# One row less of lag, and another order of the steps, in a pipelined attention pass over edges

## The edit

All steps behind `compare` move one row closer to it, and the order in the loops is another. ScalarE does `flatten(r - 1)` ahead of `negate(r + 2)`, and `power` and `weigh` stand at r - 5, not r - 6. TensorE goes from `attend(r - 2)`, `add_slots(r - 7)`, `flip(r)` to `attend(r - 1)`, `flip(r)`, `add_slots(r - 6)`. VectorE goes from `take(r - 3)`, `compare(r)`, `carry_on(r - 8)` to `compare(r)`, `take(r - 2)`, `carry_on(r - 7)`, and `score` comes one round earlier. `turned` has two places, not three. Each loop has one round less. The operations themselves, their sizes and the other rings are the same.

```diff
-        turned = ph.sb("turned", [P, 3, max(by_pe, 1), K, P])
+        turned = ph.sb("turned", [P, 2, max(by_pe, 1), K, P])
@@ scalar
                 def flatten(r):
                     act.wait_ge(flipped, r + 1)
-                    if r >= 3:
-                        act.wait_ge(attended, r - 2)
-                    act.activation(turned[:, r % 3].rearrange("p h k e -> p (h k e)"), psum_m[:, 0:K * by_pe * P],
+                    if r >= 2:
+                        act.wait_ge(attended, r - 1)
+                    act.activation(turned[:, r % 2].rearrange("p h k e -> p (h k e)"), psum_m[:, 0:K * by_pe * P],
                                    ACT.Copy).then_inc(flat_ready, 1)
                 negate(0)
                 negate(1)
-                for r in range(R + 6):
+                for r in range(R + 5):
+                    if by_pe and 1 <= r <= R:
+                        flatten(r - 1)
                     if r + 2 < R:
                         negate(r + 2)
-                    if by_pe and 1 <= r <= R:
-                        flatten(r - 1)
-                    c = (r - 6) // CH
-                    if r >= 6 and (r - 6) % CH == 0:
+                    c = (r - 5) // CH
+                    if r >= 5 and (r - 5) % CH == 0:
                         power(c, *chunks[c])
-                    if r >= 6:
-                        weigh(r - 6)
+                    if r >= 5:
+                        weigh(r - 5)
@@ tensor
-                            last = pe.matmul(psum_e[:, at:at + 1], turned[:, r % 3, h, k, :],
+                            last = pe.matmul(psum_e[:, at:at + 1], turned[:, r % 2, h, k, :],
-                for r in range(R + 7):
-                    if by_pe and 2 <= r <= R + 1:
-                        attend(r - 2)
-                    if r >= 7:
-                        add_slots(r - 7)
+                for r in range(R + 6):
+                    if by_pe and 1 <= r <= R:
+                        attend(r - 1)
                     if by_pe and r < R:
                         flip(r)
+                    if r >= 6:
+                        add_slots(r - 6)
@@ vector
-                for r in range(R + 8):
-                    if by_pe and 3 <= r <= R + 2:
-                        take(r - 3)
+                for r in range(R + 7):
                     if r < R:
                         compare(r)
-                    if r >= 8:
-                        v.drain()
-                        carry_on(r - 8)
-                    c = (r - 2) // CH - 1
-                    if r >= CH + 2 and (r - 2) % CH == 0 and c < len(chunks):
+                    if by_pe and 2 <= r <= R + 1:
+                        take(r - 2)
+                    if r >= 7:
+                        v.drain()
+                        carry_on(r - 7)
+                    c = (r - 1) // CH - 1
+                    if r >= CH + 1 and (r - 1) % CH == 0 and c < len(chunks):
                         score(c, *chunks[c])
```

## The program it belongs to

```python
def gatv2_conv(x, src, dst, Wl, Wr, att, bias, heads, ch, concat):
    n = x.shape[0]
    xl = (x @ Wl).reshape(n, heads, ch)
    xr = (x @ Wr).reshape(n, heads, ch)
    g = xl[src] + xr[dst]
    e = jnp.einsum('ehc,hc->eh', jax.nn.leaky_relu(g, NEG), att)
    e_max = jax.ops.segment_max(e, dst, num_segments=n)
    p = jnp.exp(e - e_max[dst])
    denom = jax.ops.segment_sum(p, dst, num_segments=n)
    alpha = p / denom[dst]
    out = jax.ops.segment_sum(alpha[:, :, None] * xl[src], dst, num_segments=n)
    ...
h = jax.nn.relu(gatv2_conv(x, src, dst, W1l, W1r, a1, b1, HEADS, HID, True))   # 4 heads of 128
return gatv2_conv(h, src, dst, W2l, W2r, a2, b2, 1, OUT, False)                # 1 head of 256
```

## Where the time went without the edit

| | |
|---|---|
| median of 3 runs | 9559.5 us (9554.85 to 9559.56) |
| the profiled execution | 9554.85 us, span 9553.1 us |
| four-head pass of `joint_rows` | first gather at 6532.5 us, last copy of the state at about 7663.7 us |
| its last compare (the 221st row) ends | about 7641.2 us |
| one-head pass | last compare starts at 8782.7 us, last write of state at about 8799 us |
| engines busy, whole span | PE 59%, PEld 45%, DVE 56%, ACT 32%, POOL 52% |

### Its profile

How to read it: one execution, slowest core, us unless ns; L and a number is a source line. 1 busy time by engine, 2 the same in 40 slices (tenths; PEclk the granted TensorE clock), 3 DMA queues, 4 the chain that set the end, 5 groups by cost and what they waited for, 6 DMA issues and landing times. The chain is left out here.

```text
span 9553.1 us, 104386 instructions
## 1 busy us (share of the span) xinstructions
PE 5614.4 (59%) x22765; PEld 4321.9 (45%) x22765; DVE 5320.3 (56%) x14840; ACT 3080.2 (32%) x9163; POOL 5007.7 (52%) x5076
## 2 busy tenths in 40 slices
PE   1332663582565477766666634786878854555496
PEld 0332442472343354444444433675666643323485
DVE  8664667583787521122212344457888857777332
ACT  1001882011000133323233246334777712332121
POOL 0775772465773027757757557204666526776201
PEclk9998776685776676677777755798888875555698
DMA  1221662452552025545545411006777634554254
GB/s 58 52 50 42 159 160 59 126 163 75 154 158 84 17 72 157 153 141 157 151 143 157 138 14 13 20 26 181 212 212 211 199 111 122 136 134 123 97 184 146
DMA packets 754712, 1138.54 MB, mean 119 GB/s; under 512 B 179239, under 2 KB 569050, under 8 KB 753850
## 3 DMA queue, kind: packets, MB, share of 16 engines
q0 software_dynamic: 245568, 612.79, 24.5%
q1 hardware_dynamic: 508666, 520.67, 17.1%
HBM read 798.04 MB, written 334.92 MB: 119 GB/s over the span
## 5 line engine op out<-in xcount | busy, mean ns | idle before, releaser
L635 POOL DMA_INDIRECT G<-l_mixed,src_main x1326 | 1255.9, 947 | 776.3 <-POOLq L68 373.1
L658 PE MATMUL psum<-weighed,ident 128*128 128x256 f32 x2652 | 1108.4, 561 | 529.4 <-ACT weighed L647 527.0
L771 PE MATMUL psum<-weighed,ident 128*128 128x260 f32 (+2 forms) x2380 | 850.9, 516 | 770.3 <-DVE state L836 347.8
L986 PE MATMUL psum_s<-weighed,ident 128*128 128x258 f32 (+1 forms) x2652 | 1006.6, 534 | 439.3 <-ACT weighed L938 437.1
L658 PEld LDWEIGHTS psum<-weighed,ident 128*128 128x128 f32 x2652 | 649.4, 269 | 978.1 <-ACT weighed L647 888.2
L771 PEld LDWEIGHTS psum<-weighed,ident 128*128 128x128 f32 x2380 | 606.3, 289 | 1014.5 <-issue 393.8
L680 DVE SCALAR_TENSOR_TENSOR state<-state,cont_main,psum 128x256 f32<-128x256 f32 x660 | 317.2, 481 | 1315.8 <-PE psum L658 1315.8
L903 POOL DMA_INDIRECT G<-l_left,src_main x884 | 851.1, 963 | 269.4 <-issue 269.4
L739 POOL DMA_INDIRECT G<-l_source,src_main x884 | 840.1, 950 | 280.9 <-issue 241.6
L986 PEld LDWEIGHTS psum_s<-weighed,ident 128*128 128x128 f32 x2652 | 647.0, 261 | 699.3 <-ACT weighed L938 595.5
L647 ACT ACTIVATE weighed<-G,weight_main 128x256 f32<-128x256 f32 x1326 | 601.0, 500 | 1092.0 <-DMA G<-l_mixed,src_main 1092.0
(11 more groups left out here) (435 smaller groups left out, 11612.5 us busy)
## 6 DMA issues: line engine op xcount, KB each, us to landing
run<-state SPq DMA_DIRECT2D x663, 128.0 KB, 1.9
run<-state SPq DMA_DIRECT2D x442, 129.0 KB, 3.4
w1s<-in_L_ffn_w SPq DMA_DIRECT2D x32, 1024.0 KB, 7.8
w2s<-in_L_ffn_w SPq DMA_DIRECT2D x32, 1024.0 KB
run<-state SPq DMA_DIRECT2D x221, 132.0 KB
run<-state SPq DMA_DIRECT2D x221, 130.0 KB
run<-state SPq DMA_DIRECT2D x221, 128.5 KB, 2.2
rows_i<-in_dst_rows SPq DMA_DIRECT2D x56, 448.0 KB, 4.6
```

Of the source, the lines that this page charges most:

```text
L635: pool.indirect_dma_start(out=G[:, r % RING, k, :], out_offset=None, in_=e.source, in_offset=bass.IndirectOffsetOnAxis(ap=g.src[:, r * K + ...
L658: last = pe.matmul(psum[:, r % WR, 0:F], C.ident[:], weighed[:, r % WR, k, :], start=(k == 0), stop=(k == K - 1))
L771: last = pe.matmul(psum[:, r % PB, 0:W], C.ident[:], weighed[:, r % WR, k, :], start=(k == 0), stop=(k == K - 1))
L986: last = pe.matmul(psum_s[:, r % 2, part, 0:w], C.ident[:], weighed[:, r % WR, k, part * w:(part + 1) * w], start=(k == 0), stop=(k == K - 1))
```

## A guess before measuring

VectorE was taken to bound the steady four-head pass and GpSimd's gathers the one-head pass. The sum was 9559.5 - 5 (shorter tails) + 1 (filling gain against small new VectorE waits) = about 9556 us, 8 times in 10 between 9543 and 9578.

## On the chip

The edit cost 1.5% of the run time.

The kernel took 9705.15 us (median of 4 runs, 9700.28 to 9709.96) against 9559.53 us before: ratio 1.0153, 95% interval 1.0135 to 1.0171, 146 us slower.

A forecast was written before the change was run, and what follows sets the result against it.

The forecast's parts named there:

- VectorE's small copy, moved behind the compare: Four-head pass: the copy goes behind the compare and ahead of a drain; taken as neutral, with no time in the sum.
- TensorE and ScalarE were said to have room: Steady four-head pass: busy 719.5 and 641.4 of 900 us, against 784.7 for VectorE, the bound.
- The rival of the prediction: Four-head pass: sums behind transposes delay state updates in scoreless rows, 0.5 us per chunk, 37 us, 9593 us; slower overall 0.17.
- The one-head pass was said to be bound by GpSimd's gathers: One-head pass: gathers and the time between them fill 700.5 of 700 us; no order of other engines makes it faster.
- One round fewer in each loop: Tails of both passes: eight rounds of 2.75 and 2.25 us each, one fewer per pass, about 5 us gained together.

## Looking back

### Why the prediction was wrong

**The main cause.** The change puts VectorE's 0.15 us copy of psum_e, the PSUM buffer with TensorE's attention products of a row (`take`), behind the compare. psum_e has one place, so TensorE may not begin its next round before that copy: it begins 3.0 us into VectorE's round. In the round after the scores it has by then stood idle 3.7 us, its granted clock is 0.50 (1.2 GHz), and its three steps take 6.0 us from start to end (7007.5 to 7013.5 us in the trace), so VectorE waits 2.1 us for the slot sums. VectorE was the bound, and with one such wait of about 2 us in each of 74 chunks of three rows that comes to the 146 us. With the copy alone moved back ahead of the compare the ratio to the kernel before fell from 1.0153 to 1.0012; with the late copy as the only change to the kernel before it was 1.0129; with everything as in the change but two places for psum_e (and another buffer, minus_t, moved to SBUF to make room) the waits for the sums fell from 113 to 4.0 us in 900, and the ratio was 1.0033.

**VectorE's small copy, moved behind the compare, was taken as neutral.** This is the step that failed: it stood in the sum at nothing, and alone it cost 1.29%. No reason was given for the nothing. The copy's length on VectorE, 0.15 us wherever it stands, is indeed none. But a copy out of PSUM also gives the buffer back, and `attend` has `wait_ge(taken, r)` on it. The trace before said so: the largest wait of TensorE's matmuls was for this very copy, 178.9 us in 78 waits of the 900 us. That wait did not hold up VectorE there (3.2 us of waits for the sums), because TensorE had time behind it, and it was the place where the change pushed.

**TensorE and ScalarE were said to have room.** By busy time they had (719.5 and 641.4 us of 900), but for TensorE the average hid two things. The room was at the wrong place: between the start of TensorE's round and the moment at which VectorE wants the sums there are 6.8 us with the copy moved back (7005.39 to 7012.16 us) and 4.1 us in the kernel after (7007.49 to about 7011.6); from start to end the three steps take 3.2 us at granted clock 1.00 (7013.33 to 7016.52 in the kernel after) and 6.0 at 0.50. And TensorE ran slower after its wait: sums of 1.91 us took 3.42 us, at granted clock 0.50. That was so before the change too (3.11 us at 7004.36, granted clock 0.50 from 7005.8), but with an early start it delayed nobody: it takes the late start and the low clock together. With the idle time filled by matmuls of no use (minus_t in SBUF here too) the mean clock was 0.99, the waits for the sums fell to 31.9 us and the ratio to 1.0055, with the late start still in place. The Trainium skill, "TensorE: Matmul & The Clock Gate", section "HAM oscillation — how this bites in real kernels", tells of this pattern where the wait is for a DMA: during the wait ahead of each batch of matmuls the clock falls, and the next batch starts cold. The trace agrees for a wait on another engine: after 3.67 us idle it has 0.50 at 7007.5 to 7011.8 us, and 1.00 from 7013.5.

**The rival of the prediction** was that the slot sums, now behind this row's transposes, come too late for the state update in rows without a score, at 0.5 us for each chunk and 9593 us in all. The wait was the right one (the state update for the sums), its cause and size were not: with the sums ahead of the transposes again the ratio was 1.0140 (one run), nearly the whole loss, and in the kernel after a chunk waited about 2 us, not 0.5.

**The one-head pass was said to be bound by GpSimd's gathers, which no order of the other engines makes faster.** This held: from the last copy of the four-head pass to its own it took 1135.8 us before, 1135.5 after.

**One round fewer in each loop was to end the two passes about 5 us earlier**, at an eighth of each tail. This did not come; 0.7 us did. From the start of the last compare to the last copy it was 25.3 us before (7638.4 to 7663.7) and 25.1 after (7782.4 to 7807.5) in the four-head pass, and 16.8 (8782.7 to 8799.5) and 16.3 (8926.7 to 8943.0) in the one-head pass. A tail isn't rounds of equal length: VectorE, with no compare left, waits there for the slot sums of the last rows (before: 1.67, 0.61, 2.30 and 1.21 us; after: 1.67, 0.62, 3.37 and 1.25 us), whatever number the loop gives them. What is left of the change with the copy moved back is no gain but 0.12% of loss (interval 0.03 to 0.22%), some 11 us. In that run the state update waited 9.4 us of 900 for the sums, against 3.2 before; the difference, over the 1141 us of the pass, makes about 8 us, an estimate from these rows. Which part of the change causes it was not separated.

### What to carry to other kernels

When an instruction moves within an engine's order, ask first which semaphore it raises and who waits for it, and only then how long it is: here a 0.15 us copy that empties a buffer with one place set the start of the other engine's whole round, and moving it 2.7 us later, as the only change, cost 121 us. List the waits of the engines that aren't the bound too; a large one there that costs nothing now is slack, and it should be measured from when that engine may start to when its result is wanted, not from busy shares. If that engine is TensorE, look at its granted clock behind the wait and price its steps by rows at that clock: here, after 3.7 us idle, they took 6.0 us and not 3.2.

### What the runs showed that I had not expected

With minus_t in SBUF, GpSimd's gathers took longer. VectorE's compare has G in SBUF as one input and minus_t as the other; with minus_t in SBUF rather than PSUM the compare itself hardly changed (1221 against 1215 ns in the four-head pass), but a gather took 1031 ns against 994 in the one-head pass. The groups there, 8100 to 8700 us, with minus_t in SBUF (the kernel after with two places for psum_e):

```profile
L903 POOL DMA_INDIRECT G<-l_left,src_main x300 | 309.2, 1031 | 91.4 <-issue 91.4
...
L899 POOL DMA_INDIRECT T<-l_right,tgt_main x149 | 155.2, 1042 | 45.4 <-issue 42.3 <-ACT weighed L938 3.0
```

and with minus_t in PSUM, in the kernel with the copy moved back:

```profile
L903 POOL DMA_INDIRECT G<-l_left,src_main x306 | 304.2, 994 | 93.3 <-issue 93.3
...
L899 POOL DMA_INDIRECT T<-l_right,tgt_main x153 | 155.9, 1019 | 46.6 <-issue 38.4 <-ACT weighed L938 8.2
```

Fewer gathers fit in the same 600 us (449 against 459), and as gathers bound this pass, it grew by 22 and 25 us in the two runs that had minus_t in SBUF, the one with two places for psum_e and the one with the idle time filled (1162.0 and 1165.7 us against 1140.4). In the four-head pass the gathers of G took even longer, 1059 and 1066 ns against 951, but there they aren't the bound. The Trainium skill, "SBUF — State Buffer", section "Who interferes with whom", says that a VectorE instruction with two SBUF inputs contends with a GpSimd instruction that reads SBUF; the longer gathers agree with that, but no run here shows the port itself. Both runs had other edits beside it; the place of minus_t is what they share in this pass, and it alone was not tried. They also ran on another chip than the run they are compared with; the kernel before took 9572.6 us on that one and 9574.0 on the other, so the chip alone does not make the 22 us.
